# The last four token tiles in two pairs: separate copies, turns, normalisation and projection; the last two stores on ScalarE's queue

### Which function is being tuned?

```python
xn = _layernorm(x, axis=-1)
q, k = _apply_rope(q, sin, cos), _apply_rope(k, sin, cos)
scores = jnp.where(causal, -jnp.inf, einsum('bhqk,bhsk->bhqs', q, k) / sqrt(16))
attn = jax.nn.softmax(scores, axis=-1)
out = einsum('bhqs,bhsv->bqhv', attn, v).reshape(B, S, H * dk)
attention = einsum('bsf,df->bsd', out, wo)
# experts: softmax of the gate, top 8 of 64, silu(g) * u, down, weighted sum
x = x + attention + experts
```

### What was edited?

The post step of the last half leaves the common schedule. Behind the last step ScalarE copies the bank in two pieces of two tiles. TensorE turns each pair into a bank of its own (5 and 6), VectorE takes reciprocals and multiplies pair by pair, TensorE turns each pair back into banks 0 and 7, ScalarE copies each out, and the projection of a pair waits for that pair alone. Tiles 4 and 5 are stored by SyncE as before, tiles 6 and 7 by ScalarE.

```diff
--- before.py
+++ after.py
@@ -61,6 +61,7 @@
 TABLES_AT, RANKS_AT = 4, 7
 OUT_START, LAST_OUT = 14, 36
 NEG_LAG = 2
+END_BANKS, TURNED_BANKS = (5, 6), (0, 7)
 STAGE_DMAS = 5
 BEFORE_EXPERTS = 2
 def a_units(i):
@@ -105,7 +106,7 @@
                 here = at[(g, step, j)] = []
                 if (step, j) == (7, HG - 1) and 0 <= g < G:
                     here += [("post", g, 0)]
-                if (step, j) == (3, HG - 1) and g >= 1:
+                if (step, j) == (3, HG - 1) and 1 <= g < G:
                     here += [("post", g - 1, 1)]
                 if g == G - 1:
                     for c, start, count in ((0, OUT_START, NT), (1, LAST_OUT, CT)):
@@ -334,6 +335,7 @@
         s_att = sem("att_normalised")
         s_aT = sem("att_transposed")
         s_aTe = sem("attT_ready")
+        s_end = sem("last_tiles_turned")
         s_op = sem("out_projected")
         s_res = sem("residual_ready")
         s_top = sem("top_values")
@@ -627,12 +629,12 @@
                              yd[t * P * K:(t + 1) * P * K, :].rearrange("(p k) d -> p k d", k=K),
                              ).then_inc(s_g[t % GBUFS], 16)
 
-            for t in range(NT):
+            for t in range(NT - 2):
                 sp.wait_ge(s_comb, t + 1)
                 if t < CT:
                     sp.wait_ge(s_ad, a_no[("out", 1, t)] + 1)
                 else:
-                    sp.wait_ge(s_res, (t - CT) // 2 + 1)
+                    sp.wait_ge(s_res, 1)
                 sp.dma_start(out.rearrange("(t p) d -> t p d", p=P)[t], x_sb[:, t, :]).then_inc(s_out, 16)
             sp.wait_ge(s_out, 16 * NT)
 
@@ -910,9 +912,19 @@
                         att_out(g - 1, 1)
                     if step == CT + 1:
                         att_out(g, 0)
-            att_out(G - 1, 1)
-            act.wait_ge(s_aT, 1)
-            act.activation(attT[:, HALF:N], ps[:, 0, :], ACT.Copy).then_inc(s_aTe, 1)
+            act.wait_ge(s_pv, G * NS)
+            act.wait_ge(s_ap, a_no[("post", G - 2, 1)] + 1)
+            for h in range(2):
+                act.activation(att_raw[:, HALF + h * D:HALF + (h + 1) * D], ps[:, PV_BANK + 1, h * D:(h + 1) * D],
+                               ACT.Copy).then_inc(s_acc, 1)
+            for h in range(2):
+                act.wait_ge(s_aT, h + 1)
+                act.activation(attT[:, HALF + h * D:HALF + (h + 1) * D], ps[:, TURNED_BANKS[h], 0:D],
+                               ACT.Copy).then_inc(s_aTe, 1)
+            act.wait_ge(s_res, 2)
+            act.wait_ge(s_comb, NT)
+            for t in (NT - 2, NT - 1):
+                act.dma_start(out.rearrange("(t p) d -> t p d", p=P)[t], x_sb[:, t, :]).then_inc(s_out, 16)
 
 
         @block.tensor
@@ -1230,14 +1242,25 @@
                         if j == 1 and g >= 1 and g != BEFORE_EXPERTS and step == 0:
                             pv(g - 1, NS - 1)
 
-            pe.wait_ge(s_att, 2 * G)
-            for t in range(CT):
-                last = pe.transpose(ps[:, 0, t * P:(t + 1) * P], att[:, CT + t, P:2 * P], ident[:, :])
-            last.then_inc(s_aT, 1)
-            pe.wait_ge(s_aTe, 1)
-            for m in range(CT // 2):
-                for t in (2 * m, 2 * m + 1):
-                    last = pe.matmul(ps[:, 1 + m, t % 2 * D:(t % 2 + 1) * D], attT[:, (CT + t) * P:(CT + t + 1) * P],
+            pe.wait_ge(s_ad, len(a_order))
+            for h in range(2):
+                pe.wait_ge(s_acc, 2 * G + h)
+                for t in range(2):
+                    here = CT + 2 * h + t
+                    last = pe.transpose(ps[:, END_BANKS[h], t * P:(t + 1) * P], att_raw[:, here * P:(here + 1) * P],
+                                        ident[:, :])
+                last.then_inc(s_end, 1)
+            for h in range(2):
+                pe.wait_ge(s_att, 2 * G + h)
+                for t in range(2):
+                    last = pe.transpose(ps[:, TURNED_BANKS[h], t * P:(t + 1) * P], att[:, CT + 2 * h + t, P:2 * P],
+                                        ident[:, :])
+                last.then_inc(s_aT, 1)
+            for h in range(2):
+                pe.wait_ge(s_aTe, h + 1)
+                for t in range(2):
+                    here = CT + 2 * h + t
+                    last = pe.matmul(ps[:, 1 + h, t * D:(t + 1) * D], attT[:, here * P:(here + 1) * P],
                                      w_out_sb[:, 1, :], start=True, stop=True)
                 last.then_inc(s_op, 1)
 
@@ -1638,6 +1661,14 @@
                     if (g, step) in prepare:
                         prepare[(g, step)]()
             dve.wait_ge(s_ad, len(a_order))
+            for h in range(2):
+                dve.wait_ge(s_end, h + 1)
+                bank = ps[:, END_BANKS[h], 0:D].rearrange("p (t h c) -> p t h c", h=HG, c=VW)
+                now = rec[:, 2 * h:2 * h + 2, :].rearrange("p t (h a) -> p t h a", a=1)
+                link(dve.reciprocal(now, bank[:, :, :, DK:DK + 1]))
+                dve.tensor_tensor(
+                    att[:, CT + 2 * h:CT + 2 * h + 2, (G - 1) * HG * DK:G * HG * DK].rearrange("p t (h c) -> p t h c", c=DK),
+                    bank[:, :, :, 0:DK], now.to_broadcast([P, 2, HG, DK]), ALU.mult).then_inc(s_att, 1)
             for m in range(CT // 2):
                 dve.wait_ge(s_op, m + 1)
                 two = x_sb[:, CT + 2 * m:CT + 2 * m + 2, :].rearrange("p t d -> p (t d)")
```

### What does the profiler show before the change?

One profiled execution on the slowest core, in us unless ns is written; L12 is line 12 of the kernel. 1 busy time (PEld: TensorE's weight loads), 2 busy tenths in 40 slices (PEclk: granted clock), 3 DMA queues, 4 the chain that ended last, 5 costly groups with the idle time before them and its releaser, 6 DMA issues.

```text
span 379.8 us, 7229 instructions
## 1 busy us (share of the span) xinstructions
PE 346.9 (91%) x2264; PEld 231.1 (61%) x2264; DVE 266.4 (70%) x654; ACT 170.3 (45%) x373; POOL 169.4 (45%) x195
## 2 busy tenths in 40 slices
PE   1999499999999999899999999999999999699883
PEld 1465254554456555488888888888896554345432
DVE  5798878778877778745577766677763389868822
ACT  6243661326545554433343333344332667263751
POOL 5655877777777100016665566665664400000000
PEclk9999879999999999999999999999999999889999
DMA  7036876869438663038999898989972480190011
GB/s 254 17 114 197 262 225 183 263 175 301 160 115 209 181 184 117 4 121 251 339 349 304 266 323 288 314 269 325 316 233 70 131 357 3 25 418 3 2 57 55
DMA packets 38903, 73.87 MB, mean 194 GB/s; under 512 B 7094, under 2 KB 25801, under 8 KB 37840
## 3 DMA queue, kind: packets, MB, share of 16 engines
q1 hardware_dynamic: 31344, 55.67, 46.8%
q0 software_dynamic: 6960, 17.32, 13.1%
q10 hardware_dynamic: 560, 0.41, 0.3%
HBM read 50.41 MB, written 25.05 MB: 199 GB/s over the span
## 4 chain that ended last, share of the span: by engine, by line
PE 73%; DVE 16%; DMA 3%; issue 3%; POOL 1%; ACT 1%; SPq 1%; DVEq 0%; ACTq 0%; POOLq 0%
PE ps L1114 19%; PE ps L1001 10%; PE ps L1030 8%; PE ps L1123 7%; PE ps L1047 7%; DVE x_sb L1617 6%; PE ps L1088 4%; PE ps L1011 3%; PE ps L1130 2%; PE ps L933 2%; PE ps L1005 2%; DVE mx_low L1449 2%; DVE mx L1449 2%; PE ps L1033 2%; DMA x_sb<-x 1%
## 5 line engine op out<-in xcount | busy, mean ns | idle before, releaser
L825 ACT ACTIVATE probs<-ps 128x512 f32<-128x512 f32 (+3 forms) x192 | 88.2, 491 | 90.5 <-PE ps L1033 59.4
L738 POOL DMA_INDIRECT rank_results<-work,dst x81 | 80.2, 990 | 93.7 <-DVE dst L1537 69.8
L1001 PE MATMUL ps<-kz,qz 96*128 96x512 f32 (+3 forms) x192 | 75.6, 433 | 5.1 <-DVE mx L1449 3.6
L1030 PE MATMUL ps<-qz,kz 128*128 128x512 f32 (+3 forms) x192 | 76.7, 428 | 2.4 <-issue 1.1
L733 POOL DMA_INDIRECT expert_rows<-rows,slot_i x64 | 61.7, 964 | 20.2 <-issue 19.2
L1449 DVE TENSOR_REDUCE mx<-ps 128x1 f32<-128x512 f32 (+3 forms) x88 | 53.7, 639 | 14.4 <-PE ps L1005 12.3
L1030 PEld LDWEIGHTS ps<-qz,kz 128*128 128x128 f32 x192 | 37.8, 199 | 35.7 <-ACT probs L825 19.9
L1449 DVE TENSOR_REDUCE mx_low<-ps 128x1 f32<-128x512 f32 x64 | 41.7, 685 | 18.1 <-PE ps L1001 16.4
L1001 PEld LDWEIGHTS ps<-kz,qz 96*128 96x128 f32 x192 | 38.5, 202 | 11.4 <-DVE mx L1449 5.1
L1047 PE MATMUL ps<-probs,v_aug 128*20 128x512 f32 (+3 forms) x384 | 41.5, 505 | 1.9 <-ACT probs L825 1.9
L837 ACT ACTIVATE work<-ps 96x320 f32<-96x320 f32 x32 | 13.9, 433 | 61.3 <-PE ps L1114 61.3
(11 more groups left out here) (184 smaller groups left out, 460.2 us busy)
## 6 DMA issues: line engine op xcount, KB each, us to landing
rows<-expert_rows SPq DMA_DIRECT2D x64, 136.0 KB
work<-rank_results SPq DMA_DIRECT2D x8, 1024.0 KB, 8.8
gate_up_first<-w_gu SPq DMA_DIRECT2D x8, 768.0 KB, 5.8
gate_up_second<-w_gu SPq DMA_DIRECT2D x8, 768.0 KB
qz<-qk_parts SPq DMA_DIRECT2D x16, 256.0 KB, 6.0
rows<-w_down SPq DMA_DIRECT2D x8, 384.0 KB, 4.6
down_second<-w_down SPq DMA_DIRECT2D x8, 384.0 KB
rows<-expert_rows SPq DMA_DIRECT2D x68, 34.0 KB
```

Of the source, the lines that this page charges most:

```text
L738: pool.indirect_dma_start(yd[:, :], bass.IndirectOffsetOnAxis(ap=at, axis=0), source, None, bounds_check=N * K - 1, oob_is_err=False).then ...
L825: act.activation(probs[:, step % 2, j, lo % HALF:HALF], ps[:, B_BANKS[n % len(B_BANKS)], lo % HALF:HALF], ACT.Exp, scale=DK ** -0.5).then_ ...
L1001: last = pe.matmul(bank[:, n * width:(n + 1) * width], head_rows(qz, g, j, i, 96), kz[g % SLOTS][0:96, lo // HALF, j, 0:width], start=True ...
L1030: last = pe.matmul(bank[:, a:HALF], head_rows(kz, g, j, kt, P), qz[g % SLOTS][:, half, j, a:HALF], start=True, stop=True, skip_group_check ...
```

### What were the times without the change?

| | |
|---|---|
| time, median of 3 runs | 384.57 us (383.26 to 385.27) |
| the profiled execution | 381.56 us, of it a span of 379.8 us |
| PE busy | 346.9 us (91%) |
| DVE busy | 266.4 us (70%) |
| ACT busy | 170.3 us (45%) |
| POOL busy | 169.4 us (45%) |
| chain that ended last | PE 73%, DVE 16%, DMA 3%, issue 3%, others 1% or less |
| granted TensorE clock, 370.7 to 379.8 us | 1.00 of full speed |

### What was expected?

The prediction took one chain of dependent steps, with no engine full, to set the kernel's end. Its shortening moves the last addition forward by 1.1 us and the stores add nothing, giving 383.4 us, range 381.9 to 384.8.

### What happened to the run time?

The edit hardly moved the run time (-0.42%).

The kernel takes 382.52 us in place of 384.22 (medians of 20 runs each, taken together): the ratio is 0.9958 with a 95% interval of 0.994 to 0.9975, or 1.6 us less, between 1.0 and 2.3. The profiled execution of after took 381.09 us, its span 379.3 us against 379.8.

A forecast was written before the change was run, and what follows sets the result against it.

The forecast's parts named there:

- this stretch alone is in play: End of kernel, first copy at 370.72 us to last addition at 376.96: one dependent chain, at most some 6 of 380 us.
- half-wide steps cost 0.64 of the wide ones: Steps from first copy to projection: all shrink like a copy, 0.38 us for 256 columns against 0.60 for 512.
- the first pair reaches the projection after 2.4 us: First copy's start to projection's start: 2.4 us in place of 3.52, being 2.25 if all shrank, plus unshrunk handoffs.
- the handoffs: Waits between steps ahead of the projection: they don't shrink with width, 0.1 us from the copy to the turns.
- the second pair is ready before the first pair's projection ends: At the projection: second pair trails by about 0.4 us, a pair's projection takes 1.0 us, so no gap.
- the last addition moves forward by 1.1 us: End of the chain: with a gapless projection the last addition, at 376.96 us before, comes 1.1 us earlier.
- the stores give nothing: Behind the last addition: moving two stores to ScalarE's queue gains nothing more; the same two issues follow, 0.34 us each.
- The other side: End of kernel: short steps cost as much as wide, ScalarE's stores land in 2.6 us, not 1.8; 385.4 us, no separate chance.
- The time, 383.4 us: Whole kernel: 0.3% under before; chances: faster by over 0.5% 0.17, within 0.5% 0.76, slower by over 0.5% 0.07.

### Why was the prediction close, and which terms were mis-sized?

The main cause of the gain is that the chain of dependent steps behind the last product with the values became shorter: from the start of the first copy to the end of the last addition it took 6.24 us before and 5.26 us after. With the pairs kept and all stores put back on SyncE's queue it took 5.27 us and the kernel's ratio to before stayed at 0.9957 (0.9921 to 0.9992), against 0.9958 for the whole change.

- **That this stretch alone is in play, 6 of 380 us, and that no engine is full there.** It held. ACT, DVE and TensorE work on the same data as before and wait for one another; splitting it let them work side by side. The Trainium skill's page "Perfetto Trace Analysis", section "Optimizing Scalar/DVE Operations", says that where ScalarE and VectorE aren't saturated but make other engines idle, breaking up their instructions may let work end sooner. The traces agree, with 0.98 us in this stretch.
- **That half-wide steps cost 0.64 of the wide ones, and that the first pair reaches the projection after 2.4 us.** This is the step that was mis-sized: it measured 2.54 us in place of 2.4. The 0.64 was read from ScalarE's copies, where it holds (0.39 against 0.61 us), but the other steps shrink less: the multiplication to 0.30 of 0.43 us, the turns to 0.42 and 0.44 of 0.64 and 0.67, and the reciprocal to 0.22 of 0.27. Of the handoffs, the 0.14 us from the copy to the first turns stayed, as said, but from the end of the first turns to the reciprocal it took 0.09 us in place of 0.02, which the prediction didn't have. The wide steps of the kernel before (start us, duration us, what):

```profile
372.12 0.27 DVE rec L1472
...
372.41 0.43 DVE att L1473
...
372.89 0.67 PE ps L1235 x4
```

- **That the second pair is ready before the first pair's projection ends.** It held: its copy ended at 374.30 us, some 0.6 us before TensorE was free for it. With the first projection made to wait for both copies, the chain took 5.70 us, so this overlap is worth 0.44 us.
- **That the last addition moves forward by 1.1 us.** Counted from the start of the first copy it moved by 0.98: the first pair came to the projection 0.14 us later than forecast.
- **That the stores give nothing, as SyncE's queue was hardly behind.** This term was put at nothing and measured some 0.15 us: with the stores moved alone the chain stayed at 6.24 us and the part behind it went from 2.84 to 2.69 us. Before, SyncE began the first of the last two stores 0.18 us after the last addition (377.14 against 376.96 us), as it was busy with the one ahead until 377.04; with the change ScalarE began it 0.03 us after. ScalarE's last issue is longer than SyncE's (0.48 us against 0.40), and the issues ended 0.91 us behind the last addition in place of 1.07. In the timed runs a gain of this size can't be told from none (ratio 0.9991, 0.9961 to 1.0022). The Trainium skill's page "Trainium Kernel Development and Optimization", section "Key Constraints", says that issuing DMAs from several engines at the same time only saves the sequencer's issue time. That agrees with some 0.15 us, less than one issue of 0.34.
- **The other side: short steps as dear as wide ones, and a landing of 2.6 us.** The steps did get shorter, and ScalarE's two stores took 1.8 and 1.9 us from issue to landing; the end came 2.67 us after the last addition, no later than before.
- **The time, 383.4 us in a range of 381.9 to 384.8, most likely within 0.5%.** Measured were 382.52 us and a ratio of 0.9958. The forecast took 1.1 us off, or 0.3%, all of it in the chain; the trace shows 0.98 us there and 0.17 behind it, 1.15 together. That the two sums are so close is in part luck, as too much for the chain and nothing for the stores offset each other. The timed 1.6 us (1.0 to 2.3) hold 1.15. The half microsecond between them may be the granted clock: its mean over an execution was 0.979 in the 20 runs of the change and 0.975 in 26 runs of the kernel before that were timed beside the experiments. Over these and the timed runs of three experiments, 81 in all, a run with 0.01 less clock took some 1.5 us longer; by that slope, at equal clock, an estimate of the gain is 1.2 us for the whole change, 0.9 for the pairs alone, 0.5 with the projection made to wait and -0.1 for the stores alone, each give or take some 0.7. This fits the traces; why the mean clock differed stays open.

### What carries over to other kernels?

At the end of a kernel, where one chain runs through three engines and none is full, cutting the data in two shortens the chain by what the half-wide steps save and by what the second half hides behind the first. Size each step by its own row at the smaller width, since the fixed part differs (a copy fell to 0.64 of its time, a reciprocal only to 0.81). A gain of 1 us in 380 is not to be seen in the spans of two profiled executions: measure from the first instruction that the change touches to the end, and set timed runs beside their mean granted clock.

### What was not expected of the hardware?

The kernel in which the first pair's projection waits for both copies, profiled twice, reached the first copy of this stretch at 374.61 and at 372.08 us: 2.5 us lie between two executions ahead of the stretch that was studied.

In the first of the two the granted clock fell from 1.00 to 0.50, the level of 1.2 GHz, as the projection began, and its eight matmuls took 3.63 us in place of 2.01. TensorE had been busy 0.63 of 1.40 us and 0.88 of 1.60 us ahead of it. In the second it had been busy 0.63 of 1.40 and 0.89 of 1.60 us, and the clock stayed at 1.00 through the projection: the same work just ahead, and no drop. In the profile of the whole change the clock also fell, but behind TensorE's last work, which ended at about 375.9 us (busy time by stretch of that trace: PE, PEld, DVE, ACT, POOL, then the granted clock):

```profile
374.00:376.00 2.00, 1.90 (x8) 1.35 (x8) 0.75 (x2) 0.30 (x1) 0.00 (x0) 1.00 0.00 0
376.00:378.00 2.00, 0.00 (x0) 0.00 (x0) 0.63 (x1) 0.00 (x0) 0.00 (x0) 1.00 0.58 195
378.00:380.00 2.00, 0.00 (x0) 0.00 (x0) 0.00 (x0) 0.00 (x0) 0.00 (x0) 0.67 0.20 67
```

In the profile of before it stayed at 1.00 to the end. So a drop can come early enough to cost 1.6 us here, more than the 1.15 us that the traces give to the change. Whether a shorter chain is caught by it less often was not tried.
